# Key and value weights loaded first and used unpermuted, half of kz cleared by ScalarE, and a new order of all steps

## The chip, the cores and the metric

One Trainium2 chip; the kernel runs as the same program on 8 NeuronCores, each with two of the 16 sequences, and the cores don't talk to each other. The metric is the device time of the slowest core in microseconds. Each core has TensorE (matmuls; PE in the profile), VectorE (DVE), ScalarE (ACT), GpSimd (POOL) and SyncE (SP, which issues DMAs here); ScalarE issues a few DMAs too.

## What is computed

Layer normalization of `x`, cross-attention to `ctx` with 16 query heads and 4 key heads of width 16 (rotary positions, key mask, softmax), a residual, and a feed-forward block: layer normalization, a causal three-tap convolution with a pointwise matmul and silu, a mixture of 8 experts of which two count, a root-mean-square normalization, and a gelu pair of matmuls. Cut to what matters here:

```python
Q = rope((LN(x) @ w_q).split(16 heads));  K = rope((ctx @ w_k).split(4 heads));  V = (ctx @ w_v).split(4 heads)
probs = softmax(where(mask, Q K^T / 4, min));  x1 = x + (probs V) @ w_out
u  = LN(x1) + silu(pointwise(conv3(LN(x1))))
rw = top2_softmax(u @ router);  moe = (sum_e rw[e] * silu(u @ expert[e])) @ out_w
h  = rmsnorm(u + moe);  out = x1 + h + gelu(h @ down) @ up
```

## The kernel before

A core treats its two sequences of 256 rows as four tiles of 128 rows (tiles 0 and 1 are sequence 0). Each engine has its own program and they meet in semaphores. A tile goes through: `ln1_stats` (VectorE), `centre` (GpSimd subtracts the mean), `x_turn` (TensorE transposes it), `x_first` (ScalarE copies it from PSUM), `q_proj` (TensorE), `rope_q_part` (VectorE, two multiplies), `q_sum` (GpSimd), `q_first` (ScalarE, the rounded part), `q_rest` (GpSimd, the remainder), `q_turn` and `q_pack` (TensorE, ScalarE). Keys and values of a sequence: `kv` (TensorE, from `ctx_T` and `w_kv`), `rope_k_part` (VectorE), `k_sums`, `k_first`, `k_rest`, `k_turn`, and `k_pack0` and `k_pack1`, which write the blocks of `kz` on ScalarE and VectorE. The other blocks of `kz` are zero and cleared at the start by two memsets of VectorE, each of 64 partitions by 2048 elements. `ln1_scales` needs the root that GpSimd takes after the centrings (`root1`) and the masks; in VectorE's program it stands ahead of `rope_k_part`.

Then per tile 8 `scores` matmuls into two alternating banks with a VectorE reduction each (`maxima`; score n waits for maximum n - 2), the negated maxima turned and laid into the query rows by a DMA (`negate`, `max_turn`, `max_copy`, `max_rows`), 8 transposed score matmuls `scores_T` with an exponential each on ScalarE (`exp_chunk`; `scores_T` m waits for exponential m - 2), `values`, the output projection `att_out`, and the feed-forward steps up to `experts` (16 in all, four a tile), `expert_silu`, `mix` (VectorE, weighted sum), `mix_out`, `square`, `scale_h`, `h_turn`, `down`, `gelu`, `up`, `result`, `store`. `experts_first`, `late_first` (ScalarE), `experts_rest` and `late_rest` (GpSimd) split weights into two rounded parts; only the tail needs them. `keep_warm` and `FIRST_WARM` are matmuls on a constant tile whose result nobody reads.

The order on every engine is written out by hand: the table `AT` gives each step its beats, one for each of its instances. An engine's program is a loop over the beats which, in each beat, goes through a fixed list of its steps and emits those that are due. Beats are not times; an engine does its list strictly in this order and waits where a semaphore says so. GpSimd begins with memsets (the last of `bias_rows`), then `mask_cast`, `wk_permute` and `centre`. `wk_permute` copies the key half of `w_kv` into a third part with its columns in another order. ScalarE's DMA queue holds, in order, the two masks, `w_kv` and the table `rope_k`; SyncE's holds x of sequence 0, `w_q`, `ctx` of 0, x of 1, `ctx` of 1, and, after a wait for masks and `rope_k`, the late weights and the experts' weights.

Of the kernel before, what the change touches and what calls it, by code (L numbers as in the profile page):

```python
# [8 lines left out]
F32 = mybir.dt.float32  # L9
# [5 lines left out]
ACT = mybir.ActivationFunctionType  # L15
# [8 lines left out]
P = 128  # L24
# [29 lines left out]
WARM = (6, 7, 10, 3, 5, 2)  # L54
# [6 lines left out]
for _name, _size in W_SIZES:  # L61
# [21 lines left out]
    "max_rows": (50, 70, 86, 108),  # L83
    "bias_row": (73, 74),
    "store": (216, 217, 221, 222),
    "centre": (13, 14, 28, 41),
    "q_sum": (24, 29, 52, 63),
    "k_sums": (21, 39),
    "k_rest": (25, 43),
    "root1": (15, 33),  # L90
    "wk_permute": (12,),
    "q_rest": (27, 35, 58, 68),
    "mask_cast": (11,),
    "qry_column": (23,),
    "fills": (90,),
    "bias_terms": (72,),
    "late_rest": (44,),
    "experts_rest": (53, 56, 60, 70, 73, 76, 85, 87),
    "root2": (94, 116, 133, 155),
    "route_gap": (117, 138, 162, 181),  # L100
    "routing": (128, 140, 170, 184),
    "root3": (168, 192, 207, 212),
    "residual": (183, 208, 210, 215),
    "ident_first": (14,),
    "wq_permute": (13, 18),
    "x_first": (17, 22, 33, 44),
# [23 lines left out]
    "masks": (17,),  # L130
    "ln1_scales": (19, 37),
    "key_column": (17,),
    "rope_k_part": (19, 38),
    "k_pack1": (28, 30, 48, 57),
    "rope_q_part": (21, 26, 49, 60),
    "maxima": (
        33, 34, 36, 40, 41, 43, 44, 46, 52, 53, 55, 56, 59, 63, 64, 65, 68, 70, 71, 73, 74, 75, 77, 79, 81,
        85, 86, 88, 93, 96, 98, 104),
    "negate": (47, 67, 82, 105),
    "normalise": (83, 99, 119, 142),  # L140
# [12 lines left out]
    "mask_turn": (14,),
    "any_sum": (16,),
# [1277 lines left out]
```

## Time and profile before

| | us |
|---|---|
| median of 3 runs | 111.99 |
| lowest and highest run | 110.28, 112.09 |
| profiled execution, its own time | 110.8 |
| span of its slowest core (of 8: 107.9 to 109.0) | 109.0 |
| busy on that core: PE, DVE, ACT, POOL | 100.3, 75.0, 64.3, 49.3 |

The profile is of one execution, on its slowest core unless a row says otherwise; its times count from the first instruction. The own time exceeds the span by what lies around it. Lines such as L565 are those of the code above. In a row of a timeline, the bracket gives the idle time of the engine ahead of the instruction and what ended it; x8 means eight instructions merged.

### The profile page before, as it was taken

To read this page: it belongs to the slowest core of one execution; us is meant where nothing else is said; L and a number is where in the kernel's file an instruction comes from. 1 tells how busy PE (TensorE), PEld (TensorE's weight loads), DVE (VectorE), ACT (ScalarE), POOL (GpSimd) and SP (SyncE) were. 2 spreads that over 40 slices of the span, in tenths; PEclk is the share of its full clock that TensorE was granted. 3 is DMA by queue.
4 is the path that set the end of the run, shared out by engine and by line. 5 is a ranking of instruction groups with operands and counts; after the bars stand their busy time and mean duration, and the time that the engine had idled before them with its cause. 6 is when DMAs were issued, how large, how long until landed. Compare 5 with 4: busy or idle time off the path is not lost.

```text
span 109.0 us, 1941 instructions; the slowest of 8 cores (107.9 to 109.0 us)
## 1 busy us (share of the span) xinstructions
PE 100.3 (92%) x621; PEld 76.5 (70%) x621; DVE 75.0 (69%) x188; ACT 64.3 (59%) x138; POOL 49.3 (45%) x100
## 2 busy tenths in 40 slices
PE   6955978977999999999999999999989999999990
PEld 4735845765785765676688938898778889898660
DVE  4873787879998978679367259947796864684331
ACT  0513376376999978789447996542463443447640
POOL 6939686582994936720040354203017081204620
PEclk9999999999999999999999999999999999999999
DMA  2885989600000000000000000000000000000022
GB/s 87 167 276 158 309 210 313 196 0 6 0 0 0 14 13 0 6 0 0 6 0 6 0 0 0 0 6 0 0 3 0 0 0 0 0 9 0 0 96 96
DMA packets 2842, 5.38 MB, mean 49 GB/s; under 512 B 976, under 2 KB 1936, under 8 KB 2704
## 3 DMA queue, kind: packets, MB, share of 16 engines
q1 hardware_dynamic: 2528, 5.10, 16.5%
q10 hardware_dynamic: 304, 0.17, 0.5%
q8 instruction: 5, 0.08, 0.3%
q14 instruction: 5, 0.04, 0.1%
HBM read 4.65 MB, written 0.52 MB: 47 GB/s over the span
## 4 chain that ended last, share of the span: by engine, by line
PE 68%; POOL 9%; DVE 8%; DMA 6%; issue 5%; ACTq 1%; ACT 1%; DVEq 0%; POOLq 0%
PE bank L1198 7%; PE bank L1185 7%; PE bank L1164 6%; PE bank L1053 6%; DMA w_kv<-in_w_kv 6%; PE bank L1055 6%; PE bank L1054 5%; PE bank L1059 5%; PE bank L1064 4%; PE bank L1235 4%; PE bank L1219 3%; PE bank L1134 3%; DVE mx L884 2%; PE bank L1304 2%; PE bank L1289 2%
## 5 line engine op out<-in xcount | busy, mean ns | idle before, releaser
L884 DVE TENSOR_REDUCE mx<-bank 128x2 f32<-128x512 f32 x32 | 21.3, 688 | 2.9 <-PE bank L1164 2.7
L701 ACT ACTIVATE probs<-bank 128x512 f32<-128x512 f32 x32 | 17.8, 597 | 2.9 <-PE bank L1185 2.5
L973 DVE SCALAR_TENSOR_TENSOR raw<-raw,rw 128x256 f32<-128x256 f32 x28 | 13.6, 486 | 2.8 <-ACT raw L740 1.9
L740 ACT ACTIVATE raw<-bank 128x512 f32<-128x512 f32 (+1 forms) x17 | 9.7, 571 | 9.1 <-PE bank L1059 8.0
L1164 PE MATMUL bank<-kz,q_pair 128*128 128x512 f32 x32 | 14.2, 465 | 0.4 <-DVE mx L884 0.2
L1053 PE MATMUL bank<-w_hi,q_tok 128*128 128x512 f32 (+1 forms) x34 | 13.7, 402 | 0.0
L1055 PE MATMUL bank<-w_hi,q_tok 128*128 128x512 f32 (+1 forms) x34 | 12.9, 380 | 0.0
L1054 PE MATMUL bank<-w_lo,q_tok 128*128 128x512 f32 (+1 forms) x34 | 12.9, 379 | 0.0
L1185 PE MATMUL bank<-q_pair,kz 128*128 128x256 f32 x64 | 12.3, 297 | 0.0
L1185 PEld LDWEIGHTS bank<-q_pair,kz 128*128 128x128 f32 x64 | 10.1, 189 | 2.3 <-ACT probs L701 1.1
L526 POOL TENSOR_TENSOR w_lo<-raw,w_hi 128x512 fp32r<-128x512 f32 x8 | 10.1, 1279 | 2.9 <-ACT w_hi L636 2.8
L1059 PE MATMUL bank<-bias_rows,ones_b 128*128 128x512 f32 (+3 forms) x29 | 10.1, 358 | 0.3 <-DVE q_tok L925 0.3
L1140 PE MATMUL bank<-warm 128*128 128x256 bf16 x51 | 8.5, 327 | 1.1 <-POOL warm L473 1.1
L469 POOL TENSOR_SCALAR rstd<-mv 128x1 f32<-128x1 f32 (+1 forms) x6 | 1.4, 228 | 16.2 <-DVE mv L915 15.8
L1198 PE MATMUL bank<-probs,v_aug 128*32 128x512 f32 x64 | 8.3, 603 | 0.0
L1164 PEld LDWEIGHTS bank<-kz,q_pair 128*128 128x128 f32 x32 | 5.9, 189 | 2.6 <-DVE mx L884 1.8
L1140 PEld LDWEIGHTS bank<-warm 128*128 128x128 bf16 x51 | 5.7, 117 | 2.7 <-POOL warm L473 1.1
L1055 PEld LDWEIGHTS bank<-w_hi,q_tok 128*128 128x128 f32 x34 | 6.4, 188 | 1.3
L1054 PEld LDWEIGHTS bank<-w_lo,q_tok 128*128 128x128 f32 x34 | 6.4, 189 | 0.9
L1053 PEld LDWEIGHTS bank<-w_hi,q_tok 128*128 128x128 f32 x34 | 6.4, 189 | 0.9
L1059 PEld LDWEIGHTS bank<-bias_rows,ones_b 128*128 128x128 f32 (+1 forms) x29 | 5.4, 188 | 2.1 <-issue 1.4
L470 POOL TENSOR_TENSOR rstd<-rstd,minus_half 128x1 f32<-128x1 f32 (+1 forms) x10 | 6.2, 622 | 0.8
(138 smaller groups left out, 210.0 us busy)
## 6 DMA issues: line engine op xcount, KB each, us to landing
raw<-in_w_experts SPq DMA_DIRECT2D x1, 2048.0 KB, 12.9
raw<-in_w_late SPq DMA_DIRECT2D x1, 840.0 KB, 5.2
x<-in_x_tok SPq DMA_DIRECT2D x2, 256.0 KB, 4.5
ctx_T<-in_ctx_T SPq DMA_DIRECT2D x2, 256.0 KB, 6.4
out_y<-probs SPq DMA_DIRECT2D x4, 128.0 KB, 1.7
raw<-in_w_q SPq DMA_DIRECT2D x1, 256.0 KB, 3.8
w_kv<-in_w_kv ACTq DMA_DIRECT2D x1, 128.0 KB, 6.0
norm_w<-in_norm_w SPq DMA_DIRECT2D x1, 128.0 KB, 11.2
```

Of the source, the lines that this page charges most:

```text
L526: g.tensor_tensor(wx_part(w_lo, c, WX_RESTS), wx_part(raw, c, WX_RESTS), wx_part(w_hi, c, WX_RESTS).bitcast(F32), ALU.subtract).then_inc(S ...
L701: s_.activation(probs[:, kt, grp], ST_BANK[m % 2], ACT.Exp).then_inc(S["exp_ready"], 1)
L884: v.tensor_reduce(mx[:, i].rearrange("p (a y) -> p a y", a=2)[:, :, c], S_BANK[n % 2].rearrange("p (a n) -> p a n", a=2), axis=AX.X, op=AL ...
L973: v.scalar_tensor_tensor(acc[i], ys[n % 4][:, k], weight, acc[i], ALU.mult, ALU.add).then_inc(S["comb_step"], 1)
L1053: t.matmul(dst, l_hi, r_hi, start=start, stop=False)
L1054: t.matmul(dst, l_hi, r_lo, start=False, stop=False)
L1055: return t.matmul(dst, l_lo, r_hi, start=False, stop=stop)
L1059: return t.matmul(dst, ones_b[0:rows, :], bias_rows[0:rows, at:at + n], start=start, stop=stop)
L1140: t.matmul(WARM_AT, warm[:, 0:P], warm, start=True, stop=True)
L1164: t.matmul(S_BANK[n % 2], q_pair[:, s, c, q * P:(q + 1) * P], keys_of(s, c % NG), start=True, stop=True).then_inc(S["s_mm"], 1)
L1185: last = t.matmul(ST_BANK[m % 2][:, half * T:(half + 1) * T], kz[:, s, K_SLOTS[grp][half], kt * P:(kt + 1) * P], q_pair[:, s, grp::NG, q * ...
L1198: last = t.matmul(PV_BANK[32 * grp:32 * grp + 32], v_aug[:, s, kt, grp], probs[:, kt, grp], start=(kt == 0), stop=(kt == NT - 1))
```

## The change

Six things change. The load of `w_kv` goes to the front of ScalarE's DMA queue, ahead of the masks. `wk_permute` and its wait are gone: `kv` waits for the load itself and uses the weights as they lie, keys first; `rope_k_part` reads the keys from PSUM with a step of four elements instead, and writes what it wrote before. One of VectorE's two clearings of `kz` goes to ScalarE as `kz_zero`, one activation for each sequence that multiplies a constant tile by zero; both `k_pack` wait for the sum of one and two clearings. The numbers of `keep_warm` change from 33 in six groups to 28 in seven. And `AT` is another table: nearly every step of every engine has other beats. `exp_chunk` begins at beats 56, 59, 60, 61 instead of 57, 58, 59, 60, and `scores_T` at 54, 57, 59, 60 instead of 56, 56, 58, 59. The groups of `keep_warm` come in the order of their beats, so group 2 (2 matmuls) stands ahead of group 1 (1). Cut to these parts and to the steps that are spoken of:

```diff
@@ -51,7 +51,7 @@
 WARM_COLS = 256
 FIRST_WARM = 18
 
-WARM = (6, 7, 10, 3, 5, 2)
+WARM = (4, 1, 2, 13, 3, 2, 3)
 MASKED = -float(2.0 ** 100)
 
 
@@ -80,103 +80,103 @@
 
 
 AT = {
...
-    "centre": (13, 14, 28, 41),
...
-    "k_rest": (25, 43),
...
-    "wk_permute": (12,),
-    "q_rest": (27, 35, 58, 68),
...
+    "centre": (12, 13, 25, 32),
...
+    "k_rest": (24, 46),
...
+    "q_rest": (26, 35, 55, 66),
...
-    "fills": (90,),
...
-    "late_rest": (44,),
-    "experts_rest": (53, 56, 60, 70, 73, 76, 85, 87),
...
-    "wq_permute": (13, 18),
-    "x_first": (17, 22, 33, 44),
...
-    "k_pack0": (28, 29, 46, 54),
-    "q_pack": (31, 32, 39, 41, 62, 65, 73, 74),
...
+    "fills": (41,),
...
+    "late_rest": (73,),
+    "experts_rest": (49, 53, 57, 63, 68, 71, 88, 91),
...
+    "kz_zero": (12, 16),
...
+    "wq_permute": (11, 14),
+    "x_first": (15, 17, 33, 38),
...
+    "k_pack0": (27, 28, 52, 54),
+    "q_pack": (29, 31, 41, 43, 63, 66, 71, 77),
...
-    "expert_silu": (134, 137, 139, 144, 149, 156, 161, 168, 174, 177, 183, 185, 189, 196, 199, 201),
-    "mix_first": (160, 178, 193, 207),
-    "square": (167, 192, 206, 211),
...
-    "gelu": (210, 212, 217, 218),
-    "late_first": (43,),
-    "experts_first": (50, 52, 70, 82),
...
+    "expert_silu": (133, 134, 144, 145, 150, 153, 168, 169, 171, 177, 182, 189, 191, 194, 198, 201),
+    "mix_first": (154, 180, 199, 207),
+    "square": (172, 188, 208, 210),
...
+    "gelu": (206, 211, 216, 217),
+    "late_first": (32,),
+    "experts_first": (46, 50, 57, 86),
...
-    "mix": (135, 139, 146, 150, 158, 160, 164, 170, 176, 178, 182, 187, 195, 197, 200, 202),
...
-    "keep_warm": (13, 16, 23, 31, 55, 57),
...
-    "x_turn": (16, 21, 29, 42),
-    "kv": (17, 35),
-    "q_proj": (19, 24, 46, 50),
-    "k_turn": (26, 27, 45, 53),
-    "q_turn": (28, 30, 37, 40, 60, 63, 71, 72),
...
+    "mix": (137, 140, 145, 148, 161, 164, 170, 174, 184, 186, 188, 190, 194, 197, 201, 203),
...
+    "keep_warm": (12, 16, 14, 23, 30, 38, 51),
...
+    "x_turn": (13, 16, 32, 37),
+    "kv": (16, 36),
+    "q_proj": (18, 23, 45, 55),
+    "k_turn": (25, 26, 49, 51),
+    "q_turn": (27, 29, 40, 42, 58, 61, 69, 72),
...
-    "max_turn": (48, 68, 84, 107),
...
+    "max_turn": (48, 67, 82, 106),
...
-    "values": (66, 76, 84, 92, 99, 107, 130, 132),
...
-    "experts": (114, 120, 135, 140, 144, 152, 155, 161, 167, 173, 178, 182, 185, 192, 195, 199),
...
+    "values": (64, 76, 84, 92, 99, 106, 127, 140),
...
+    "experts": (113, 119, 133, 136, 142, 149, 153, 161, 166, 170, 176, 181, 187, 190, 194, 199),
...
 }
 BEATS = 1 + max(max(beats) for beats in AT.values())
 
@@ -207,7 +207,7 @@
     with ctx:
 
         raw = sb("raw", [P, W_COLS])
-        w_kv = sb("w_kv", [P, 3, NK, NG * DH])
+        w_kv = sb("w_kv", [P, 2, NK, NG * DH])
         w_qp = sb("w_qp", [P, NK, D])
         w_hi = sb("w_hi", [P, W_COLS - SPLIT_AT], F32R)
         w_lo = sb("w_lo", [P, W_COLS - SPLIT_AT], F32R)
@@ -346,7 +346,7 @@
         UP_BANK = MID_BANK[:TILES // 2] + LAST_BANK[TILES // 2:]
 
         names = """x_in0 x_in1 ctx_in0 ctx_in1 mask_in w_kv_in w_q_in rope_k_in w_late_in w_up_in wx_in bias_in bias_clear small_in
-            id_ready va_ones half_ready ones_ready warm_ready kt_filled qt_filled kz_clear wk_perm wq_perm z_zero w_hi_ready w_lo_ready wx_hi_ready wx_lo_ready ident_cast norm_ready
+            id_ready va_ones half_ready ones_ready warm_ready kt_filled qt_filled kz_clear wq_perm z_zero w_hi_ready w_lo_ready wx_hi_ready wx_lo_ready ident_cast norm_ready
@@ -479,11 +479,6 @@
             g.memset(q_tok.rearrange("p i (x r) -> p (i x) r", r=HALF_BLOCK)[:, :, MAX_ROW:].bitcast(F32), 0.0).then_inc(S["qt_filled"], 1)
             g.memset(bias_rows.bitcast(F32), 0.0).then_inc(S["bias_clear"], 1)
 
-            def wk_permute(_):
-                pool.wait_ge(S["w_kv_in"], 16)
-                g.tensor_copy(w_kv[:, 2].rearrange("p k (g c) -> p k g c", g=NG),
-                              w_kv[:, 0].rearrange("p k (c g) -> p k g c", g=NG)).then_inc(S["wk_perm"], 1)
-
             def q_rest(i):
                 pool.wait_ge(S["qt_filled"], 1)
                 pool.wait_ge(S["q_ready"], i + 1)
@@ -600,8 +595,6 @@
                     k_rest(s)
                 for s in due("root1", beat):
                     root1(s)
-                for c in due("wk_permute", beat):
-                    wk_permute(c)
                 for i in due("q_rest", beat):
                     q_rest(i)
                 for c in due("mask_cast", beat):
@@ -635,11 +628,16 @@
             def copy(dst, src, done):
                 s_.activation(dst, src, ACT.Copy).then_inc(S[done], 1)
 
+            act.dma_start(w_kv.rearrange("p a k n -> p (a k n)"), a["w_kv"]).then_inc(S["w_kv_in"], 16)
             act.dma_start(mask8[0:TILES], a["key_mask"].rearrange("b (t p) -> (b t) p", p=P)).then_inc(S["mask_in"], 16)
             act.dma_start(mask8[TILES:2 * TILES], a["qry_mask"].rearrange("b (t p) -> (b t) p", p=P)).then_inc(S["mask_in"], 16)
-            act.dma_start(w_kv[:, 0:2].rearrange("p a k n -> p (a k n)"), a["w_kv"]).then_inc(S["w_kv_in"], 16)
             act.dma_start(rope_k, a["rope_k"]).then_inc(S["rope_k_in"], 16)
             act.preload_act_table(ACT.Exp)
+
+            def kz_zero(s):
+                act.wait_ge(S["warm_ready"], 1)
+                s_.activation(kz[0:BLOCK, s, NG:2 * NG], warm[0:BLOCK, 0:T].unsqueeze(1).to_broadcast([BLOCK, NG, T]), ACT.Copy,
+                              scale=0.0).then_inc(S["kz_clear"], 1)
 
             def ident_first(_):
                 act.wait_ge(S["id_ready"], 2)
@@ -670,7 +668,7 @@
             def k_pack0(n):
 
                 s, kt = divmod(n, NT)
-                act.wait_ge(S["kz_clear"], 2)
+                act.wait_ge(S["kz_clear"], 1 + B)
                 act.wait_ge(S["kt_mm"], n + 1)
                 copy(kz[0:BLOCK, s, 0:NG, kt * P:(kt + 1) * P], KT_BANK[n][0:BLOCK].rearrange("p (g t) -> p g t", g=NG), "kz0_ready")
 
@@ -756,6 +754,8 @@
                 s_.activation(gl[i][0:HID], MID_BANK[i][0:HID, 0:P], ACT.Gelu, bias=down_b[0:HID]).then_inc(S["gl_ready"], 1)
 
             for beat in range(BEATS):
+                for s in due("kz_zero", beat):
+                    kz_zero(s)
                 for c in due("ident_first", beat):
                     ident_first(c)
                 for j in due("wq_permute", beat):
@@ -851,17 +851,17 @@
                 ks = KV_BANK[s][:, 0:NT * 2 * NG * DH].rearrange("p (t a c) -> p t a c", t=NT, a=2)
                 for part, table in ((rk1, 0), (rk2, 1)):
                     v.tensor_tensor(part.rearrange("p (t g c) -> p t g c", t=NT, g=NG),
-                                    ks[:, :, 1].rearrange("p t (g c) -> p t g c", g=NG),
+                                    ks[:, :, 0].rearrange("p t (c g) -> p t g c", g=NG),
                                     rope_k[:, :, table].unsqueeze(2).to_broadcast([P, NT, NG, DH]),
                                     ALU.mult).then_inc(S["rope_k_step"], 1)
                 if s == 0:
                     dve.wait_ge(S["va_ones"], 1)
                 v.tensor_copy(v_aug[:, s, :, :, 0:DH],
-                              ks[:, :, 0].rearrange("p t (g d) -> p t g d", g=NG)).then_inc(S["v_ready"], 1)
+                              ks[:, :, 1].rearrange("p t (g d) -> p t g d", g=NG)).then_inc(S["v_ready"], 1)
 
             def k_pack1(n):
                 s, kt = divmod(n, NT)
-                dve.wait_ge(S["kz_clear"], 2)
+                dve.wait_ge(S["kz_clear"], 1 + B)
                 dve.wait_ge(S["kt_mm"], n + 1)
                 v.tensor_copy(kz[BLOCK:P, s, NG:2 * NG, kt * P:(kt + 1) * P],
                               KT_BANK[n][BLOCK:P].rearrange("p (g t) -> p g t", g=NG)).then_inc(S["kz1_ready"], 1)
@@ -996,7 +996,6 @@
             v.memset(v_aug, 1.0).then_inc(S["va_ones"], 1)
             v.memset(k_tok.rearrange("p s t (x r) -> p (s t x) r", r=HALF_BLOCK)[:, :, MAX_ROW:], 1.0).then_inc(S["kt_filled"], 1)
             v.memset(kz[BLOCK:P, :, 0:NG].bitcast(F32), 0.0).then_inc(S["kz_clear"], 1)
-            v.memset(kz[0:BLOCK, :, NG:2 * NG].bitcast(F32), 0.0).then_inc(S["kz_clear"], 1)
             for beat in range(BEATS):
                 for i in due("ln1_stats", beat):
                     ln1_stats(i)
@@ -1066,14 +1065,14 @@
 
             def kv(s):
                 pe.wait_ge(S[f"ctx_in{s}"], 16)
-                pe.wait_ge(S["wk_perm"], 1)
+                pe.wait_ge(S["w_kv_in"], 16)
                 if s == 1:
                     pe.wait_ge(S["xT_ready"], 3)
                     pe.wait_ge(S["q_ready"], 2)
                 for kt in range(NT):
                     for k in range(NK):
                         last = t.matmul(KV_BANK[s][:, kt * P:(kt + 1) * P], ctx_T[:, s, k, kt * P:(kt + 1) * P],
-                                        w_kv[:, 1:3, k], start=(k == 0), stop=(k == NK - 1))
+                                        w_kv[:, :, k], start=(k == 0), stop=(k == NK - 1))
                 last.then_inc(S["kv_mm"], 1)
 
             def x_turn(i):
```

## Rows read from the trace of the kernel before

**Rows 1.** Table of cores: span and mean granted clock of each.
```profile
core 2: 109.0 us, clock 1.000
...
core 3: 107.9 us, clock 0.994
```

**Rows 2.** Chain that ended last, slowest core: start us, us, what.
```profile
1.61 6.04 DMA w_kv<-in_w_kv
...
7.71 0.40 POOL w_kv L484
...
30.64 0.66 PE bank L1134 x4
```

**Rows 3.** Windows: busy us (instructions) by engine, granted clock, DMA share, GB/s.
```profile
20.00:25.00 5.00, 4.26 (x25) 2.98 (x23) 4.23 (x11) 3.04 (x6) 3.47 (x6) 1.00 0.20 56
25.00:30.00 5.00, 4.43 (x27) 3.48 (x27) 4.82 (x8) 4.36 (x7) 3.32 (x4) 1.00 0.01 3
30.00:40.00 10.00, 9.89 (x64) 6.55 (x63) 8.78 (x17) 8.67 (x18) 7.40 (x9) 1.00 0.04 7
```

**Rows 4.** Timeline, slowest core, 4 to 12 us: start, us, engine, line.
```profile
4.46 1.76 DVE L999 MEMSET kz<- 64x2048 f32 x1 [0.48 <-issue]
...
5.00 0.65 ACT L652 ACTIVATE w_qp<-raw 128x256 f32<-128x256 f32 x1 [1.23 <-DMA raw<-in_w_q]
...
5.58 0.28 POOL L500 CAST mask_b<-mask 8x128 bf16<-8x128 uint8 x1
...
8.10 1.86 POOL L565 TENSOR_SCALAR xc<-x,mv 128x256 f32<-128x256 f32 x2
...
8.27 0.33 SPq L427 DMA_DIRECT2D raw<-in_w_late  x1
...
9.43 1.06 PE L1075 MATMUL bank<-w_kv,ctx_T 128*128 128x128 f32 x8
...
10.59 1.13 PE L1096 MATMUL bank<-w_qp,xT 128*128 128x256 f32 x4
...
11.26 0.16 DVE L822 SCALAR_TENSOR_TENSOR scale<-rstd,alive 128x2 f32<-128x2 f32 x1 [2.19 <-POOL rstd L470]
```

**Rows 5.** The same timeline on core 3, whose w_kv came earlier.
```profile
6.95 1.86 POOL L565 TENSOR_SCALAR xc<-x,mv 128x256 f32<-128x256 f32 x2 [0.43 <-DVE mv L815]
```

**Rows 6.** Loads: of x (two), issue of ctx_T's first, of ctx_T (two).
```profile
DMA to landing us min/median/max: 2.6/4.5/6.4
...
1.64 0.49 SPq L422 DMA_DIRECT2D ctx_T<-in_ctx_T  x1
...
DMA to landing us min/median/max: 6.2/6.4/6.6
```

**Rows 7.** Groups by form: shapes, count, busy us, mean ns, idle before.
```profile
L636 ACT ACTIVATE w_hi<-raw 128x1024 fp32r<-128x1024 f32 x4 | 4.1, 1046 | 0.0
...
L853 DVE TENSOR_TENSOR rk<-bank,rope_k 128x128 f32<-128x128 f32 x4 | 1.0, 286 | 0.3 <-issue 0.3
...
L652 ACT ACTIVATE w_qp<-raw 128x256 f32<-128x256 f32 x2 | 1.3, 638 | 1.2 <-DMA raw<-in_w_q 1.2
...
L636 ACT ACTIVATE xT<-bank 128x256 f32<-128x256 f32 x4 | 1.5, 382 | 5.4 <-PE bank L1064 5.4
```

**Rows 8.** Timeline, slowest core, 11 to 18 us.
```profile
11.77 1.25 PE L1140 MATMUL bank<-warm 128*128 128x256 bf16 x10
...
14.57 0.74 POOL L491 TENSOR_TENSOR q_tok<-qf,q_tok 128x256 fp32r<-128x256 f32 x1 [0.41 <-ACT q_tok L636]
...
16.32 0.41 PE L1064 MATMUL bank<-ident,xc 128*128 128x128 f32 x2 [0.30 <-issue]
...
17.25 1.10 PE L1164 MATMUL bank<-kz,q_pair 128*128 128x512 f32 x2
```

**Rows 9.** Timeline, slowest core, tail: TensorE's one gap there.
```profile
79.49 0.36 PE L1059 MATMUL bank<-bias_rows,ones_b 128*128 128x256 f32 x1 [0.35 <-DVE q_tok L925]
```

**Rows 10.** TensorE's warm-up matmuls on core 1: duration ns min/median/max.
```profile
L1140 PE MATMUL bank<-warm x51: 272/396/421, 1.1 to 28.9; 128*128 128x256 bf16 x51
```

More of the change, by code:

```diff
@@ L127 @@
-    "experts_first": (50, 52, 70, 82),
-    "ln1_stats": (11, 12, 24, 31),
-    "mask_columns": (14,),
[L130 to L135, printed above, removed]
-    "maxima": (
[L137 to L140, printed above, removed]
@@ L153 @@
-    "mask_turn": (14,),
-    "any_sum": (16,),
-    "x_turn": (16, 21, 29, 42),
-    "kv": (17, 35),
-    "q_proj": (19, 24, 46, 50),
-    "k_turn": (26, 27, 45, 53),
-    "q_turn": (28, 30, 37, 40, 60, 63, 71, 72),
+    "max_rows": (50, 68, 83, 108),
+    "bias_row": (84, 85),
+    "store": (215, 216, 220, 221),
+    "centre": (12, 13, 25, 32),
+    "q_sum": (23, 30, 51, 61),
+    "k_sums": (20, 39),
+    "k_rest": (24, 46),
+    "root1": (14, 28),
+    "q_rest": (26, 35, 55, 66),
+    "mask_cast": (11,),
@@ new lines @@
+    "qry_column": (22,),
+    "fills": (41,),
+    "bias_terms": (76,),
+    "late_rest": (73,),
+    "experts_rest": (49, 53, 57, 63, 68, 71, 88, 91),
+    "root2": (94, 115, 134, 161),
+    "route_gap": (117, 136, 175, 182),
+    "routing": (129, 147, 176, 190),
+    "root3": (173, 188, 209, 211),
+    "residual": (180, 212, 214, 215),
+    "kz_zero": (12, 16),
+    "ident_first": (5,),
+    "wq_permute": (11, 14),
+    "x_first": (15, 17, 33, 38),
+    "k_first": (22, 45),
+    "q_first": (24, 34, 53, 65),
@@ new lines @@
+    "k_pack0": (27, 28, 52, 54),
+    "q_pack": (29, 31, 41, 43, 63, 66, 71, 77),
+    "max_copy": (49, 68, 83, 107),
+    "exp_chunk": (
+        56, 59, 60, 61, 64, 68, 69, 72, 73, 75, 76, 80, 81, 83, 84, 89, 90, 91, 93, 96, 100, 101, 104, 105,
+        111, 114, 115, 121, 122, 125, 127, 130),
+    "o_copy": (79, 95, 109, 142),
+    "on_first": (88, 103, 124, 155),
+    "z_taps": (97, 118, 136, 157),
+    "gate_tanh": (108, 126, 149, 176),
+    "u_first": (110, 135, 156, 181),
+    "route_tanh": (129, 146, 175, 190),
@@ new lines @@
+    "expert_silu": (133, 134, 144, 145, 150, 153, 168, 169, 171, 177, 182, 189, 191, 194, 198, 201),
+    "mix_first": (154, 180, 199, 207),
+    "square": (172, 188, 208, 210),
+    "h_first": (183, 200, 213, 215),
+    "gelu": (206, 211, 216, 217),
+    "late_first": (32,),
+    "experts_first": (46, 50, 57, 86),
+    "ln1_stats": (10, 11, 23, 24),
+    "mask_columns": (14,),
+    "masks": (15,),
+    "ln1_scales": (18, 31),
+    "key_column": (16,),
+    "rope_k_part": (18, 38),
+    "k_pack1": (28, 29, 53, 55),
@@ new lines @@
+    "rope_q_part": (20, 25, 48, 59),
+    "maxima": (
+        32, 33, 35, 36, 40, 41, 43, 44, 46, 50, 52, 56, 58, 61, 63, 64, 67, 69, 70, 72, 73, 75, 76, 79, 81,
+        84, 86, 88, 89, 94, 97, 103),
+    "negate": (47, 66, 80, 105),
+    "normalise": (83, 98, 118, 150),
+    "add_stats": (91, 112, 132, 159),
+    "apply_norm": (96, 117, 136, 163),
+    "conv": (100, 120, 142, 167),
+    "silu_residual": (108, 127, 152, 177),
+    "u_rest": (111, 139, 157, 183),
+    "top_two": (115, 134, 173, 182),
@@ L180 @@
+    "mix_turn": (152, 179, 197, 206),
+    "mix_out": (159, 184, 203, 206),
+    "h_turn": (180, 198, 212, 214),
+    "down": (202, 209, 215, 216),
+    "up": (210, 213, 217, 218),
 }
```

67 lines of the change are left out of this document (16 added, 51 removed).

## Prediction

> **What bounds the kernel now.** I read the table of cores first: the slowest core spans 109.0 us and the quickest 107.9 [rows 1]. The chain that ended last comes next, on the slowest core. It begins with a wait of 6.04 us for the load of w_kv, goes through GpSimd's two centrings, and from 30.64 us on it lies on TensorE's own order, with short detours, to the last store [rows 2]. TensorE is busy 9.89 of the 10 us from 30 to 40 [rows 3]. So the kernel is a front of 30 us that waits, and 76 us of almost gapless matmuls behind it: a microsecond won in front reaches the end if the same matmuls follow as densely.
>
> The timeline of the front shows what holds it [rows 4]. GpSimd has cast the masks by 5.86, but next in its order stands wk_permute, which waits for w_kv until 7.71; the centring of x (two of 0.93) therefore runs from 8.10 to 9.96. On another core w_kv came earlier, and there the centring starts at 6.95 [rows 5]: VectorE's second clearing of kz ends only at 6.22, and the statistics of x come behind it. So two things hold the centring, the later of them decides, and the 1.15 us between these two cores is the 1.1 us between their spans. Everything after hangs on it: the kv matmuls start at 9.43, the first query projection at 10.59 and ends at 11.72, VectorE gets its scale at 11.26 [rows 4].
>
> **The change part by part.**
>
> *w_kv off GpSimd and the clearing off VectorE.* Removed from GpSimd: the wait and one copy of 0.40. Removed from VectorE: 1.76 and the 0.48 idle ahead of it. Statistics can start at about 4.0, since x, SP's first load, landed 2.6 us after its issue in the first microsecond [rows 6]. They are ready 0.8 later (6.15 to 6.95 on the core of rows 5), at 4.8. GpSimd is free at 5.86, which now decides: centring 5.86 to 7.72 instead of 8.10 to 9.96, **2.2 us** earlier, and the scale at 11.26 - 2.2 = 9.05.
>
> *What is late next.* kv0 waits for w_kv itself, for ctx and, in TensorE's new order, stands behind x_turn1. ctx of the first sequence lands 6.2 to 6.6 us after its issue at 1.64, so at 7.85 to 8.25 [rows 6]; x_turn1 takes 7.85 to 8.25 as well. kv0 starts near 8.4, not 9.43: of the 2.2 us, 1.0 is left. With its 1.06 and the projection's 1.13 [rows 4], q_proj0 ends at 10.6 instead of 11.72: **1.1 us**. w_kv itself, at the head of its queue, is no gate: behind 512 KB of other loads it landed at 7.65 [rows 2], and now only x runs beside it.
>
> *ScalarE's clearing.* Two activations of 64x1024; the nearest row is the copy of 128x1024, 1.05 each [rows 7]. One stands ahead of wq_permute1, one ahead of x_first1. ScalarE idled here: with w_q at 5.0 [rows 4], possibly 0.8 later because w_kv's 128 KB now go ahead of it (estimate: w_q's 256 KB landed 1.7 us behind x's 256 KB, so half of that), wq_permute0, kz_zero0, wq_permute1 and x_first0 end at 5.8 + 0.64 + 1.05 + 0.64 + 0.38 = 8.5, ahead of q_proj0 at 9.5. Cost nothing, by the 1.0 us left; if w_q lands later than 6.8, each microsecond beyond costs one. k_pack0 now waits for both, done by 10, against a k_turn at 13. On VectorE k_pack1 waits for the same count; its queue holds nothing else that could start.
>
> *Strided keys.* The rotation now reads keys from PSUM with a step of four elements. Unstrided it takes 0.29 for 128 elements [rows 7]. No row shows VectorE with that step. ScalarE's wq_permute, which gathers with a step, takes 0.64 where a plain copy of as many elements takes 0.38 [rows 7]: 1.0 ns an element, so 0 to 0.13 for each of four instructions; the old form is the contiguous one, so a gain is excluded. The first pair is hidden by the 0.3 us until q_proj0 ends; the second lies on a full VectorE. I take 0.1, between ends of 0 and 0.26. The Trainium skill's page "Advanced Engine Details and Errata" (Memory Cachelines) speaks against this edit: PSUM lines hold two FP32 values, and consecutive elements should be contiguous for best throughput. If that cost a whole second access an element, the pair would take 0.57 more, by that sentence alone.
>
> *GpSimd's order.* centre2 (0.94) moves ahead of q_rest0, which had waited 0.41 [rows 8] for ScalarE's q_first0: q_rest0 comes 0.53 later, so of 1.1 us 0.6 is left at q_turn0. But x_turn2 (0.41 and 0.30 idle [rows 8]) leaves TensorE's order between q_turn0 and q_turn1 and goes behind scores0, which gives 0.5 back. scores0 starts near 16.15, not 17.25 [rows 8]: **1.1 us**. The 13 warm-up matmuls at 0.125 [rows 8] ahead of q_proj1 end at 12.2 and k_turn's data comes at 13: hidden.
>
> *Scores.* From the first maximum VectorE sets the pace: 32 reductions that two buffers couple to the score matmuls. It is busy 4.23 of the 5 us from 20 and 4.82 of those from 25 [rows 3], 0.95 idle, because k_pack and the rotation of tile 2 wait for matmuls ordered late. In the new order x_turn3 and q_proj2 come earlier relative to the maxima, and x, keys and weights are there, so I count the idle as gone: lead 1.1 + 0.95 - 0.1 = **1.95 us**. Two moves take part of it back. experts_first2 (1.05) now stands on ScalarE between exp_chunk0 and exp_chunk1, and scores_T3 waits for exp_chunk1: about 0.5 after the slack of the matmuls between. GpSimd's fills now come before k_rest1; the k_turn2 that needs it stands behind max_turn0, later than both, so 0. late_rest and two of the experts' remainders are needed only in the tail. Lead: **1.5 us**.
>
> *From 30 us to the end.* The same matmuls stand in another order. The five warm-ups fewer (0.6) fall in the front, where TensorE waits anyway: 0. In the tail I followed each wait. values7 goes from before to behind experts2, experts3 and x2_turn2, so tile 3's chain to experts12 starts some 4 us later; its steps, spread between expert matmuls of other tiles, move together by less and less until router3, and experts12 has its place behind them as before. The mixes of tiles 1 and 2 come later, but each silu still stands one whole expert ahead of the matmul that needs its bank. gelu0 with its table load now stands before mix_first3 and square2: square2 about 0.8 later by the load and the gelu, but square3, which ends the chain, is not. The one stall of this stage, 0.35 at mix_out0 [rows 9], may go. I count 0.2 won, between a loss of 0.6 and a win of 0.6.
>
> **Sum.** 1.5 + 0.2 = 1.7. The profiled execution took 110.8 (span 109.0 and 1.8 around it): 109.1. The median shown, 111.99, is 1.2 above it. I read that as w_kv landing later still on some core, as it separates cores in rows 4 and 5. In such a run ctx is late too and is now the gate, about 1 us later than above: 110.1. **I say 109.8**, between the two.
>
> **Rivals.**
> *The clock of TensorE.* At the start one warm-up matmul takes 0.42, later 0.27; on another core more than half of all 51 are slow [rows 10], where the granted clock of the profile is read as 1.00 throughout. I take the slow ones for the level of 1.2 GHz. The change runs 22 of them instead of 24 at the start and 3 instead of 7 behind the masks, so one core may enter kv0 at the low level. For it: the late rise of that core, near 7 us. Against: the old order idles 1.3 us there too and keeps its level. Price: kv0 doubled, 1.06, leaves 0.7: 111.0. If the level lasts through q_proj0, the 13 warm-ups and q_proj1 (1.13 + 1.2 + 1.03 more) all of the gain goes and 2.2 to 2.7 is lost: about **114, slower**; that is decided by whether q_proj1 starts at the low level. 0.13 and 0.06.
> *Masks behind w_kv.* They now follow it on ScalarE's queue, and mask_cast stands ahead of the centring. The row for it: rope_k, behind w_kv on this queue, landed at 8.2, when SP issued w_late [rows 4], half a microsecond after w_kv. If the masks land at 7.0, the centring starts at 7.3, 1.4 later than above, and 1.2 of that shows at kv0: 111.0; if at 8.5, 112.5. Against: w_kv meets little traffic now. The page "DMA: Bandwidth & Descriptors" of the Trainium skill (Queues, rings and completion order) says that each DMA engine consumes a ring's descriptors in order, which would put the masks behind w_kv's. 0.11.
> *The order gives it back.* A list laid out anew can trade the front's gain for stalls in the 76 us behind, where there are almost none: 1 to 1.7 us, 111 to 112. Against: by the waits followed above each has room. 0.13.
> *The change clears nothing from the path*, since w_kv is early in many runs: the old floor is then the clearing (core of rows 5), which is also removed, leaving about 1.0: 110.9. 0.07.
>
> **How the numbers follow.** Forecast (108.6 to 110.6) 0.50, rivals 0.19, 0.11, 0.13, 0.07. 2%, about what a measurement of this kernel can tell from no change, is 109.75 and 114.2; the forecast lies on that edge, so a little under half of all is faster: 0.44. Slower by over 2%: 0.04; within: 0.52. Range 108.5 to 111.9: the rivals' 111 and 110.9 are inside, the strong forms of clock, masks and order left out.
>
> **What would show it.** Right: the centring starts near 5.9, kv0 near 8.4 and no longer behind the scale, scores0 near 16.2, VectorE without idle from 20 to 28, then no new gaps on TensorE. Wrong: mask_cast after 6.5; kv0's matmuls at double length; scores0 earlier but the first values matmul not; new waits of TensorE behind 60 us.

## The result and the profile after

The change made the kernel slower, by 0.5 to 1.4 per cent. Its four first runs have a median of 112.42 us (111.62 to 112.94) against 111.86 for the kernel before, ratio 1.0135 [1.0081, 1.0188]; beside the experiments it was timed again: 112.36 us, ratio 1.0055 [1.0008, 1.0103]. The forecast was 109.8. Medians beside a ratio are of all runs; runs with a whole die slowed don't count in the ratios, the table and the differences below, nor do those over 1.5% above the fastest of their kernel in the ratios, and as these fall unevenly on the kernel before, I compare experiments by medians and by the spans of their cores, not by ratios of different sessions. The profiled execution took 111.62 us.

The table of cores of the changed kernel, as [rows 1] (span and mean granted clock):

```profile
core 0: 108.2 us, clock 0.993
...
core 2: 109.8 us, clock 0.998
core 3: 107.9 us, clock 1.000
```

One core is slower than any in the trace of the kernel before, and the others have gained little: they span 107.9 to 108.5, where before it was 107.9 to 109.0. The chain that ended last on core 2 (start us, us, what), as [rows 2]:

```profile
93.00 0.17 POOL top_w L533
...
95.53 0.49 DVE raw L988
...
96.07 0.44 PE bank L1063 x2
```

This chain breaks off at 93.00, where the profile shows nothing that released GpSimd's step, so it says nothing of the front; what became of the wait for w_kv is read from the timelines below. The windows of [rows 3], on the same core of the changed kernel (busy us by engine PE, PEld, DVE, ACT, POOL, granted clock, DMA share, GB/s):

```profile
20.00:25.00 5.00, 4.60 (x28) 3.35 (x26) 4.63 (x12) 2.88 (x5) 2.69 (x8) 1.00 0.15 42
25.00:30.00 5.00, 4.85 (x31) 3.90 (x31) 4.94 (x10) 4.72 (x8) 5.00 (x5) 1.00 0.01 3
30.00:40.00 10.00, 9.65 (x61) 6.16 (x60) 8.14 (x14) 8.39 (x18) 6.85 (x9) 1.00 0.01 3
```

VectorE's idle time from 20 to 30 fell from 0.95 to 0.43, and TensorE is busy 9.45 of these 10 us instead of 8.69; from 30 to 40 TensorE lost 0.24. The front, as [rows 4, 5], first on core 0 of the changed kernel:

```profile
5.58 0.28 POOL L495 CAST mask_b<-mask 8x128 bf16<-8x128 uint8 x1
5.87 1.85 POOL L560 TENSOR_SCALAR xc<-x,mv 128x256 f32<-128x256 f32 x2
...
8.10 1.06 PE L1074 MATMUL bank<-w_kv,ctx_T 128*128 128x128 f32 x8
...
9.00 1.03 PE L1095 MATMUL bank<-w_qp,xT 128*128 128x256 f32 x4
9.02 0.16 DVE L822 SCALAR_TENSOR_TENSOR scale<-rstd,alive 128x2 f32<-128x2 f32 x1 [0.45 <-POOL rstd L470]
...
15.55 0.47 PE L1163 MATMUL bank<-kz,q_pair 128*128 128x512 f32 x1
```

and on core 2, the slowest:

```profile
6.17 0.28 POOL L495 CAST mask_b<-mask 8x128 bf16<-8x128 uint8 x1 [0.56 <-DMA mask<-in_qry_mask]
6.45 1.84 POOL L560 TENSOR_SCALAR xc<-x,mv 128x256 f32<-128x256 f32 x2
...
9.09 1.73 PE L1074 MATMUL bank<-w_kv,ctx_T 128*128 128x128 f32 x8
...
10.66 1.03 PE L1095 MATMUL bank<-w_qp,xT 128*128 128x256 f32 x4
```

On core 0 everything stands where it was forecast or earlier, the first score of [rows 8] too, and GpSimd goes from the masks straight to the centring: the permutation and its wait are gone. On core 2 two things went wrong at once: the masks landed 0.6 late, and the eight matmuls of kv0 took 1.73 instead of 1.06. The granted clock reads 1.00 there (as it does for the first warm-ups at 0.42), but where it reads 0.50 the same eight take 1.91 (e4 below), so I take 1.73 for a time at the level of 1.2 GHz: core 2's clock had not risen yet. VectorE's reading of the keys with a step of four elements, on core 3, against the 286 ns of [rows 7] (duration ns min/median/max):

```profile
L853 DVE TENSOR_TENSOR rk<-bank,rope_k x4: 281/286/292, 9.3 to 19.1; 128x128 f32<-128x128 f32 x4
```

It costs nothing at all. The gap of [rows 9] in the tail has another place, ahead of a turn, and is hardly shorter (core 2):

```profile
80.10 0.44 PE L1063 MATMUL bank<-ident,mid 128*128 128x128 f32 x2 [0.28 <-DVE mid L920]
```

The warm-ups of core 2, as [rows 10]:

```profile
L1139 PE MATMUL bank<-warm x46: 272/406/421, 1.1 to 26.0; 128*128 128x256 bf16 x46
```

### The profile page after: what moved, and what is told of

It is laid out like the page before. It is cut to its first block and busy times, and to the rows that moved or that the text cites. A ratio compares the mean times of both kernels' runs of the same rounds, so it can differ in the third digit from the quotient of the medians.

```text
span 109.8 us, 1931 instructions; the slowest of 8 cores (107.9 to 109.8 us)
## 1 busy us (share of the span) xinstructions
PE 102.0 (93%) x616; PEld 77.4 (70%) x616; DVE 74.3 (68%) x187; ACT 65.5 (60%) x140; POOL 49.5 (45%) x99
## 5 line engine op out<-in xcount | busy, mean ns | idle before, releaser
L1163 PE MATMUL bank<-kz,q_pair 128*128 128x512 f32 x32 | 14.7, 465 | 1.0 <-DVE mx L884 0.5
L469 POOL TENSOR_SCALAR rstd<-mv 128x1 f32<-128x1 f32 (+1 forms) x6 | 1.5, 246 | 15.6 <-DVE mv L915 15.5
L469 POOL TENSOR_SCALAR rstd<-ssum 128x1 f32<-128x1 f32 x4 | 1.2, 295 | 13.9 <-ACT probs L746 13.9
L470 POOL TENSOR_TENSOR rstd<-rstd,minus_half 128x1 f32<-128x1 f32 (+1 forms) x10 | 6.7, 665 | 0.8
```

The lines of the kernel that those rows point to most:

```text
L1163: t.matmul(S_BANK[n % 2], q_pair[:, s, c, q * P:(q + 1) * P], keys_of(s, c % NG), start=True, stop=True).then_inc(S["s_mm"], 1)
```

## The experiments

Theory A: TensorE's clock in the front takes the gain. Theory B: the new order gives it back behind 30 us.

**The change again (e4).** No edit.

> The changed kernel again, beside the others on one chip, for the share of cores at a lower granted clock and for a second trace of eight cores. Both theories: ratio 1.005 to 1.02; A: the run is as long as its cores with a lower clock, and those without it span 107.9 to 108.5; B: also the best cores are not below 107.9.

112.36 us, 12 runs (112.11 for the ten that count). Its trace caught four disturbed cores. One of them, core 1, span 109.8; TensorE by windows (busy us, granted clock, DMA share, GB/s):

```profile
6.00:8.00 2.00, 0.85 (x8) 0.95 0.78 263
8.00:10.00 2.00, 1.98 (x10) 0.50 0.06 24
10.00:12.00 2.00, 2.00 (x10) 0.69 0.52 161
12.00:14.00 2.00, 2.00 (x16) 1.00 1.14 334
```

and what it did, from its timeline:

```profile
1.09 4.17 PE L1139 MATMUL bank<-warm 128*128 128x256 bf16 x22 [1.09 <-POOL warm L473]
6.39 0.16 PE L1145 MATMUL bank<-unit,mask_b 8*128 8x8 bf16 x1 [1.12 <-POOL mask_b L495]
7.31 0.41 PE L1063 MATMUL bank<-ident,xc 128*128 128x128 f32 x2 [0.76 <-POOL xc L560]
...
8.68 1.91 PE L1074 MATMUL bank<-w_kv,ctx_T 128*128 128x128 f32 x8
10.39 1.45 PE L1095 MATMUL bank<-w_qp,xT 128*128 128x256 f32 x4
```

This clock had risen early (the 22 warm-ups took 4.17, on core 2 above 4.88), so the same 22 matmuls ended sooner, at 5.26, and TensorE had next to nothing to do until 7.31. Just before 8 us the granted clock falls from its higher level, 2.4 GHz, to the lower, and kv0 and most of the first query projection run at that. An early rise and the idle time don't settle it core by core: on core 3 of the same trace the 22 warm-ups took 4.14 and the first turn came at 6.92, and kv0 took 1.06; core 5, with 4.16 and 6.92, lost its level. Which core falls stays open. A core to which this happens has a mean granted clock of 0.984 or so over the whole run, which makes such cores easy to count. The count misses a clock that rises late, as on core 2 above: core 4 of this trace, the fourth disturbed one, takes 1.82 for kv0 and reads 0.999.

| kernel | runs | with a core at 0.985 or less | such cores | median us, runs with / without |
|---|---|---|---|---|
| before (in four sessions) | 79 | 47 | 67 of 632 | 112.03 / 110.60 |
| the change (both timings) | 14 | 13 | 35 of 112 | 112.31 / 111.62 (one run) |
| edits, old order and warm-ups (e1) | 6 | 0 | 0 of 48 | 109.56 |
| new order alone (e2) | 6 | 6 | 41 of 48 | 113.65 |
| change with 14 warm-ups (e3) | 12 | 0 | 0 of 96 | 110.57 |
| before with 4 and 3 warm-ups (e5) | 13 | 13 | 78 of 104 | 112.18 |
| before with 6 and 14 (e6) | 12 | 1 | 1 of 96 | 112.24 / 110.69 |

In the change the cores counted span 110.0 on average, the others, a few late risers among them, 108.4: the fall costs 1.6 us or a little more, and with eight cores one is nearly always hit. In the one run without such a core, the profiled one, core 2 rose late.

**The edits alone (e1).** The changed code with the old `AT` and the old counts.

```diff
-WARM = (4, 1, 2, 13, 3, 2, 3)
+WARM = (6, 7, 10, 3, 5, 2)
 # AT of the kernel before without wk_permute, and
+    "kz_zero": (14, 19),
```

> The edits alone: w_kv first and not permuted, half of the clearing on ScalarE, but the old order and the old counts of warm-ups. Theory A (TensorE's clock in the front takes the gain): the old warm-ups keep the clock as before, kv0 takes 1.06 on all cores, and the front's gain shows: 109 to 110.5, ratio 0.975 to 0.99. Theory B (the new order gives the gain back behind 30 us, TensorE being all but full there): also faster, 109.5 to 110.5, since the old order stays. Both fall if this is 112 or more: then the edits themselves cost something (strided keys, ScalarE's queue, masks late).

109.56 us (109.28 to 109.70), ratio 0.9834 [0.9779, 0.9890]. The edits gain about what the front promised, and the damage lies in the order and the counts that came with them.

**The new order alone (e2).** The new `AT` and counts on the code of before.

```diff
-WARM = (6, 7, 10, 3, 5, 2)
+WARM = (4, 1, 2, 13, 3, 2, 3)
 # AT of the changed kernel without kz_zero, and
+    "wk_permute": (11,),
+    "mask_cast": (10,),
```

> The new order and its counts of warm-ups alone, with w_kv permuted and the clearing on VectorE as before. Theory A: cores at a lower granted clock (0.984 to 0.985) or with kv0 at 1.7 instead of 1.06 appear as often as with the change, ratio 1.005 to 1.02, and cores without either are no slower than before (107.9 to 109). Theory B: undisturbed cores too are slower than before by 0.5 to 1.0 us (108.4 to 110), with new gaps of TensorE between 30 and 60 us.

113.65 us, ratio 1.0215 [1.0153, 1.0276], 41 of 48 cores with a low mean clock: A, and worse than expected. The centring comes later here (6.95 to 8.21), so TensorE idles longer between the warm-ups and kv0 than in the change. The other seven are not all undisturbed. Four of them are in the trace, and cores 4, 5 and 6 there read 1.000 but take 1.91 or 1.92 for kv0, so their clock rose late; only core 1 is undisturbed (kv0 1.06), and it spans 109.2. Its centring starts at 6.95, as on core 3 of the kernel before, and its score 15 at 31.14 (31.09 there), but it spans 1.3 more: what B says, on one core.

**More warm-ups in the change (e3).**

```diff
-WARM = (4, 1, 2, 13, 3, 2, 3)
+WARM = (8, 2, 4, 13, 3, 2, 3)
```

> The changed kernel with 14 warm-up matmuls instead of 7 ahead of kv0 (8, 4 and 2 for 4, 2 and 1), nothing else. Theory A: kv0 takes 1.06 on all cores, few or no cores at 0.985, 109.8 to 110.8, ratio 0.98 to 0.99. Theory B: no change against the changed kernel, ratio 1.005 to 1.02, and the undisturbed cores stay at 108.0 to 108.5.

110.57 us (110.13 to 110.87), ratio 0.9949 [0.9907, 0.9991]; no disturbed core. Windows of core 1, to be held against those of e4:

```profile
6.00:8.00 2.00, 1.69 (x17) 1.00 0.75 221
8.00:10.00 2.00, 2.00 (x17) 1.00 0.57 141
10.00:12.00 2.00, 2.00 (x18) 1.00 1.14 422
```

Seven matmuls that compute nothing are worth 1.5 us (112.11 of e4 against 110.57). But A is not all: this kernel has the clock, and its cores still span 108.23 on average where those of e1 span 107.14. B has the other 1.1.

**The counts in the kernel before (e5, e6).** (The first takes out six.)

```diff
-WARM = (6, 7, 10, 3, 5, 2)
+WARM = (4, 3, 10, 3, 5, 2)    # e5
+WARM = (6, 14, 10, 3, 5, 2)   # e6
```

> The kernel before with 7 warm-up matmuls fewer... that is 4 and 3 instead of 6 and 7 around the masks, nothing else. Theory A (the counts of warm-ups alone decide whether the granted clock falls in front of kv0): most runs have cores at 0.984 to 0.985, their granted clock 0.50 between 8 and 12 us, ratio 1.01 to 1.02. Rival C (the clock falls because of the edits or the new order, not the counts): no more such cores than before, ratio 0.995 to 1.005.

> The kernel before with 14 warm-up matmuls instead of 7 behind the mask's matmul, nothing else. Theory A: no core at 0.985 any more, all runs between 110.2 and 110.9, ratio 0.985 to 0.995: then part of what the kernel before pays in its median is the same fall of the clock. Rival C: its runs spread as before (110.3 to 112.1), ratio 0.997 to 1.003.

e5: 112.18 us, ratio 1.0041 [0.9993, 1.0090]; 78 of 104 cores disturbed instead of about a tenth. Its median is only 0.15 above that of the kernel before in the same session (112.03), less than expected, because two thirds of the latter's runs there were caught as well. e6: 110.74 us, ratio 0.9931 [0.9889, 0.9972]; one disturbed core in 96. So the counts alone, without edits and without the new order, bring the fall or take it away, and the spread of the kernel before between 110.3 and 112.1 is this fall too. How long TensorE waits counts beside them: e2 has the change's counts and more such cores.

**Where the new order loses (e7).** For this I compare starts of matmuls at points up to which both orders have done the same steps (but for one turn more in the old order ahead of scores0); between such points a step that is early says nothing. All on core 3 but e7 (core 4), read from the timelines:

| start us of | before | change | e1 | e3 | e7 | e13 |
|---|---|---|---|---|---|---|
| scores0 | 16.09 | 15.53 | 15.41 | 15.54 | 15.00 | 15.54 |
| score 15 | 31.09 | 29.97 | 30.41 | 29.99 | 29.89 | 30.00 |
| first expert matmul | 54.10 | 53.41 | 53.42 | 53.44 | 52.92 | 53.64 |
| ninth | 79.66 | 79.12 | 78.94 | 79.16 | 78.64 | 79.14 |
| sixteenth | 94.69 | 94.52 | 94.01 | 94.55 | 94.07 | 94.20 |
| h_turn3 | 102.34 | 102.48 | 101.69 | 102.51 | 102.06 | 101.85 |

With the old order the lead is kept to the hundredth: e1 is ahead of before by 0.68 at each of the first three points and still by 0.65 at h_turn3. With the new order the change is ahead by 1.12 at score 15, 0.69 at the first expert, 0.17 at the sixteenth, and 0.14 behind at h_turn3. e7 has the old order up to the first expert matmul and the new one from there:

```diff
 # TensorE's order: the old one to its 101st step, then the new one
-... experts0 and all behind it as in e1
+... experts0 and all behind it as in the change; likewise the other engines
```

> The edits with the old order and old counts up to TensorE's first expert matmul (53 us) and the new order from there on. Theory B1 (the new order loses its microsecond in the tail, between the first expert and the end): 1.0 us above the edits alone, 110.4 to 110.8, ratio 0.987 to 0.993. Rival B2 (it loses it in the front and among the scores): as the edits alone, 109.5, ratio 0.980 to 0.985.

110.43 us, ratio 0.9864 [0.9796, 0.9931] (110.26 for the five runs that count). At the first expert it is 0.50 ahead of e1, at h_turn3 0.37 behind: 0.87 lost in the tail, on undisturbed cores (0.82 on its core 3). B1.

**Clearing first (e8).**

```diff
-    "kz_zero": (14, 19),
-    "ident_first": (14,),
+    "kz_zero": (1, 2),
+    "ident_first": (3,),
```

> The edits with the old order, but ScalarE clears its half of the blocks ahead of everything else, in the 2 us in which it waits for w_q, so that the second permutation of w_q and the first query projection no longer stand behind it (0.68 of waiting in the edits alone). If the lockstep holds (what is won in front reaches the end whole): 0.6 to 0.8 less than the edits alone, 108.7 to 109.0, ratio 0.971 to 0.978. If another wait ends there instead: 109.3 to 109.6.

109.64 us, ratio 0.9803 [0.9737, 0.9869]: the other answer, as e1. On its core 1 the second permutation of w_q starts at 8.00 behind x's first copy, which waits for TensorE's turn at 7.27; in e1 on that core it starts at 8.00 too, so there it was the copy, not the clearing, that held it. The projection starts at 8.68, in e1 at 8.69. The 0.68 of waiting was on e1's core 0, whose w_q came late: its first permutation starts at 6.47, on core 1 at 5.11.

**Masks first (e9).** e1 with the two mask loads ahead of w_kv again.

```diff
-            act.dma_start(w_kv..., a["w_kv"])...
             act.dma_start(mask8[0:TILES], ...)
             act.dma_start(mask8[TILES:2 * TILES], ...)
+            act.dma_start(w_kv..., a["w_kv"])...
```

> The edits with the old order, but the two mask loads again ahead of w_kv on ScalarE's queue. In the edits alone 4 of 8 cores have mask_cast at 5.99 to 6.17 instead of 5.58, and the longest of the eight is mostly one of these. Theory D (the masks behind w_kv are late on some cores and set the slowest): mask_cast at 5.58 on all cores, the slowest core 0.2 to 0.5 shorter, 109.0 to 109.4, ratio 0.972 to 0.982. Rival (w_kv, now third on its queue, comes late instead, as in the kernel before): kv0 after 8.0 on some cores, 109.6 to 110.5.

109.19 us (109.12 to 109.41), ratio 0.9877 [0.9847, 0.9907], the lowest median of all. mask_cast is at 5.58 on all eight cores. The longest core is 107.3 to 107.6 where e1 had 107.5 to 107.9. The rival is seen on one core of the trace, whose kv0 starts at 8.41 and which spans 107.6; it cost less than the masks did.

**Old behind new (e10), the same joined with e8's front (e11).** The new order up to score 15 and the old one behind; GpSimd changes over behind its first `k_sums1`.

```diff
 # GpSimd, change and e13: ... k_sums1 fills k_rest1 experts_rest q_sum2 ...
+# GpSimd, e10 and e11:    ... k_sums1 k_rest1 late_rest q_sum2 experts_rest ...
```

> The edits with the new order (and 14 warm-ups ahead of kv0) up to TensorE's score 15 (30 us) and the old order behind it. At that point, where both orders have done the same steps, the new order leads the old by 0.42 on one core. If the lockstep behind it holds, the end comes 0.4 earlier than with the edits alone: 109.0 to 109.3, ratio 0.972 to 0.980. If the lead is lost again: 109.5 to 109.8.

> Three parts joined: ScalarE clears first and permutes w_q ahead of x's copy, the old order and warm-ups up to score 2, the new order from there to score 15, the old order behind. Should hold the front of the old order (scores0 at 15.3 to 15.4 on most cores) and the 0.54 that the new one wins between score 2 and score 15: spans of 106.4 to 106.7 on undisturbed cores, 108.7 to 109.2, ratio 0.968 to 0.977. If the two gains overlap: 109.3 to 109.6.

Both slower, which neither answer had: 111.51 us, ratio 1.0080 [1.0045, 1.0115], and 111.47, 1.0080 [1.0052, 1.0108]. On core 3 of e10 score 9 is 2.13 ahead of e1, score 10 only 0.73, score 13 is 1.29 behind. Its timeline there:

```profile
22.74 0.17 DVE L884 TENSOR_SCALAR neg_max<-mx 128x16 fp32r<-128x16 f32 x1
22.84 1.26 POOL L509 TENSOR_TENSOR w_lo<-raw,w_hi 128x512 fp32r<-128x512 f32 x1
22.94 1.19 DVE L886 SCALAR_TENSOR_TENSOR neg_max<-mx,neg_max 128x16 fp32r<-128x16 f32 x1
...
24.28 0.27 PE L1163 MATMUL bank<-ident,neg_max 128*32 128x128 f32 x1 [1.08 <-DVE neg_max L886]
```

VectorE's second step of negate0, 0.18 elsewhere, takes 1.19: it starts 0.1 after a subtraction of GpSimd and ends with it. TensorE waits 1.08 for it.

**GpSimd's order alone (e13), and joined with e9's masks (e14).** e10 with GpSimd's new order kept to its last `experts_rest`; e14 is e11 with that and with the masks first.

> As e10, the new order up to score 15 and the old one behind, but GpSimd keeps the new order up to its last experts_rest, so that the clearing of z (fills) again stands ahead of k_rest1 and the first experts_rest starts behind the first negate. Theory E (e10 lost its lead because VectorE's second step of negate0 stood 1.19 instead of 0.18 behind GpSimd's experts_rest): that step takes 0.18 again, the lead at score 15 is 0.4 again, and the end keeps what no later negate loses: 0 to 0.4 ahead of the edits alone, 109.1 to 109.6. Rival (the orders of the other engines don't fit together behind score 15): negate0 short, but the end 1 us or more behind the edits alone, above 110.5.

> e11 with GpSimd's order as in e13 and the masks ahead of w_kv as in e9. Theory E: 108.6 to 109.1, below e9, with negate's second step at 0.18. Rival: as in e13, above 110.

The same instants in e13:

```profile
22.73 0.17 DVE L884 TENSOR_SCALAR neg_max<-mx 128x16 fp32r<-128x16 f32 x1
22.94 0.18 DVE L886 SCALAR_TENSOR_TENSOR neg_max<-mx,neg_max 128x16 fp32r<-128x16 f32 x1
23.20 1.28 POOL L513 TENSOR_TENSOR w_lo<-raw,w_hi 128x512 fp32r<-128x512 f32 x1 [0.32 <-ACT w_hi L621]
...
23.26 0.27 PE L1163 MATMUL bank<-ident,neg_max 128*32 128x128 f32 x1
```

109.80 us, ratio 0.9842 [0.9791, 0.9893]: 1.7 won by GpSimd's order alone (on core 3 the spans are 109.0 and 107.3). Theory E holds for negate0, which is worth 1.0 of it: score 10 starts at 23.77 here and at 24.79 in e10. Much of the rest is a wait of 0.51 of e10's TensorE, at 28.94, for a remainder of the query rows that GpSimd takes behind two weight subtractions in e10 and behind one here (it starts at 28.16 and 26.36). The lead at score 15 is 0.41, and then it goes again, to 0.22 behind e1 at the first expert; behind that nothing more is lost. e14: 109.34 us, ratio 0.9799 [0.9749, 0.9849], above its forecast and no better than e9 (109.19, another session): what the new order wins among the scores it doesn't hold. In both runs the same step of negate1 still takes 0.66 to 0.67, on all eight cores, where e1 has 0.18.

**One step of the tail (e12).** e3 with `down0` between `mix_turn3` and `mix_out3`.

```diff
 # TensorE
-experts15 down0 mix_out2 mix_turn3 mix_out3 down1 ...
+experts15 mix_out2 mix_turn3 down0 mix_out3 down1 ...
```

> The changed kernel with 14 warm-ups ahead of kv0 (as in the third run), and down0 moved from ahead of mix_out2 to between mix_turn3 and mix_out3, where the old order has it. Of the 0.5 that the new order loses between experts15 and the end, mix_out3's wait for the copies of its turn should go: 0.2 to 0.3 less from experts15 to the end on each core; in the time 110.2 to 110.5. If the loss is spread over other switches: 0.1 or less.

110.86 us, ratio 1.0002 [0.9958, 1.0046], and 0.27 later at h_turn3 than e3 (102.78 against 102.51 on core 3). Neither expectation holds: the step stood better where the change has it. Which steps of the tail cost the 0.8 stays open; only that its order costs them is shown.

## Why the prediction was wrong

**Right, in the front.** On core 0 the centring starts at 5.87 instead of 8.10, the scale at 9.02 (9.05 forecast), kv0 at 8.10 (8.4), the projection ends at 10.03 (10.6), the clearing on ScalarE is hidden, scores0 starts at 15.5 to 16.0 on undisturbed cores (16.15). The strided read cost 0 instead of 0.1, with a median of 286 ns before and after. The Trainium skill's page "Advanced Engine Details and Errata" (Memory Cachelines) asks that every two consecutive elements in PSUM be contiguous for best throughput; for this instruction the traces do not bear that out. That a win in front reaches the end was right as well, where the order is kept (e1).

**Wrong first: the clock.** The step that failed is the rival's "the old order idles 1.3 us there too and keeps its level". It had been read from one execution in which no core fell; in 47 of 79 runs of the kernel before one does. The rival was named with its place, but at 0.13 and 0.06, against what is in fact every run of the change that was counted (13 with a fall, one with a late rise). Its price was about right in kind: on core 1 of e4 kv0 takes 1.91 and the projection 1.45, between the weak and the strong form. The rival weighed only a clock that rises late (core 2 of the profile); three of the four disturbed cores in e4's trace had risen before kv0 and then fell.

**Wrong second: the median.** I read the 1.2 us between the profiled execution and the median as a w_kv that lands later still. e6 shows what it was: the kernel before without the fall takes 110.74.

**Wrong third: the order.** "I count 0.2 won" from 30 us to the end, between a loss of 0.6 and a win of 0.6: on core 3 it lost 1.26, namely 0.43 between score 15 and the first expert and 0.83 from there to h_turn3 (from 0.69 ahead to 0.14 behind). The waits came out much as followed: from the first expert to h_turn3 both orders run the same 292 matmuls, and TensorE stands idle for 0.35 before and 0.34 in the change. But its busy time is 47.89 and 48.73, and what makes the same matmuls take 0.84 longer in another order stays open; following waits doesn't price it. In the 0.43 one part is the port below: TensorE waits 0.26 at negate1. The lead of 1.5 at 30 us is not the term that failed. It was summed for the slowest core, and there score 15 is 2.23 ahead (32.26 on core 2 before, 30.03 on core 0 of the change), against 1.12 on core 3, whose w_kv had come early. In both pairs 1.3 of it is gone at h_turn3.

**The masks** were the rival at 0.11. With w_kv ahead of them they came late on one to four of the eight cores of each trace (in e1 on three, not four as the expectation of e9 says), mostly by 0.1 to 0.6 and on four cores by more (mask_cast at 6.79 in e7, 6.64 in e8, 6.63 and 6.44 in e10, instead of 5.58), less than the 1.4 of the rival; the slowest core pays it, about 0.4 (e9 against e1, another session). The Trainium skill's page "DMA: Bandwidth & Descriptors" (Queues, rings and completion order) says that a DMA engine consumes a ring's descriptors in order. The traces agree: with w_kv behind the masks mask_cast stood at 5.58 on all eight cores of e9.

By terms, from the 110.6 that the kernel before takes without a fall: the edits -1.0 (e1, 109.56), the new order +1.0 (e3, 110.57), the clock +1.5 (e4, 112.11).

## What to carry to other kernels

A matmul that computes nothing can be work: before an edit shortens a wait or drops warm-ups, look at the granted clock of every core in several runs, and at the length of the first matmuls, as a clock that rises late doesn't show in the mean; here more warm-ups ahead of the first matmul that matters were worth 1.5 us. With a hand-written order on an engine that is full, measure a lead only where both orders have done the same steps, and change the order apart from the edits: here the edits with the old order and the masks first take 109.19 us, and the new order with its counts turned the same edits into a loss. And when the slowest of eight cores is the metric, a disturbance that hits three cores in ten hits nearly every run.

## What the runs showed of the hardware

GpSimd can hold up VectorE. In e10 a VectorE step of 0.18 with two operands in SBUF stood 1.19, until GpSimd's subtraction was done. It is in the change itself too, at negate1 (core 3):

```profile
31.14 0.17 DVE L892 TENSOR_SCALAR neg_max<-mx 128x16 fp32r<-128x16 f32 x1
31.23 0.73 POOL L486 TENSOR_TENSOR q_tok<-qf,q_tok 128x256 fp32r<-128x256 f32 x1 [0.41 <-ACT q_tok L629]
...
31.34 0.65 DVE L894 SCALAR_TENSOR_TENSOR neg_max<-mx,neg_max 128x16 fp32r<-128x16 f32 x1
...
32.05 0.28 PE L1171 MATMUL bank<-ident,neg_max 128*32 128x128 f32 x1 [0.26 <-DVE neg_max L894]
```

This is 0.47 longer than in the kernel before, where all four take 0.18. It is so on all eight cores, in e10 and in the change; in the traces of all runs this step took 0.65 to 1.20 in each of the 88 cases in which a wide subtraction of GpSimd had started before it, and 0.17 to 0.18 in the other 424. VectorE's reductions, which read PSUM, ran beside GpSimd at their usual length (0.69). The Trainium skill's page "SBUF — State Buffer" (SBUF: two separate sides) has this as a rule: a VectorE instruction with two SBUF inputs and a GpSimd instruction that reads SBUF share a port pair, and whichever starts first holds it for its whole length. The traces agree for these meetings: both blocked steps above end within 0.04 of GpSimd's instruction. They don't agree for every such pair. `mix`'s second kind of step has two inputs in SBUF as well, and took 0.46 to 0.49, as without it, in all 176 cases beside the power step of GpSimd's root, which had started before it and reads SBUF. That step lasts as long as the subtraction at negate1 (0.73), but handles one element a partition. On core 3 of the change (the view calls the buffer in which mix's operands lie `raw`):

```profile
82.27 0.98 DVE L973 SCALAR_TENSOR_TENSOR raw<-raw,rw 128x256 f32<-128x256 f32 x2
82.42 0.73 POOL L470 TENSOR_TENSOR rstd<-rstd,minus_half 128x1 f32<-128x1 f32 x1
```

So look at what GpSimd handles, not only at how long it takes. An order that fits on paper by durations can put a wide pair side by side, and then it costs up to a full GpSimd instruction.
